# First layer's convolution in a Toom-Cook form over columns, with ScalarE rounding the split operands

## The chip, the cores and the metric

The program runs on the 8 NeuronCores of one Trainium2 chip, one image of the batch on each, with no exchange between the cores. A NeuronCore has TensorE (PE, matrix products into PSUM), VectorE (DVE), ScalarE (ACT), GpSimd (POOL) and SyncE (SP, which here issues the DMAs). The metric is the device time of the slowest core, in microseconds (us). A difference under 2% counts as no change.

## The reference

Four layers are applied to x (8, 96, 56, 56). The change is in the first one, a windowed attention whose logits come from a 7x7 convolution:

```python
qkv = einsum('oc,bchw->bohw', w_qkv, x) + b_qkv          # x is group-normalised first
qk = concatenate([q * scale, k], axis=1)                  # per head: 64 channels, 3 heads
attn = conv(qk, w_dm, 7x7, padding 3) + b_dm + bias       # 49 logits per pixel and head
attn = softmax(attn, over the 49)
out = sum_i shifted(v, i) * attn[i]                       # 7x7 window of values
out = einsum('oc,bchw->bohw', w_proj, out) + b_proj       # added to x
```

Three more layers follow (a clustering attention, a Fourier mixer with a quantised feed-forward net, a linear attention with another); the change does not touch them.

## The kernel before

**The convolution.** `layer0` keeps q and k of one head as 128 rows: 64 channels at even image rows and the same 64 at odd ones, so that four row offsets (`NJ`) cover the window's seven rows. A product makes both of a pair's logit rows at once (`2 * TAPS` = 98 outputs) for 28 row pairs of 14 columns each (392 moving columns). What is left is a one-dimensional convolution over columns with 7 taps, made with fewer products by a two-level three-way splitting: even and odd columns, and each of these again. It gives 3 groups of 3 members per head; `FILTERS` lists their short taps, 17 in all. Each short tap takes `NJ` x 3 products, since float32 operands are split into a rounded high part and a low rest (high x high, high x low, low x high): 204 products of 392 columns per head, L514.

**Who does what.** VectorE forms each member's column stream from `qk` (`streams`, L737), rounds it (L739) and takes the rest (L740); for the first head it also prepares the taps (L700, L701) between the streams. TensorE multiplies. ScalarE evacuates member 0 of each group to `base`, VectorE the other two into `logit`, adding what the groups share (`phases_out`, L754, L759, L761). The logits of a column phase lie 4 elements apart.

**After a head.** TensorE transposes its logits (`turn`, L529), VectorE takes maxima and subtracts (`shift`, L773, L774), ScalarE exponentiates (L666), VectorE sums and scales (`normalise`, L785 to L788). SP stores the weights to DRAM as a skewed image (L451) and loads them back as a banded matrix (L464), with which TensorE multiplies the values (`gather`, L555). Both go in two steps of half an image per head. A step's bands are loaded only when the gather of the other half before it has ended, since `band` has two halves and the loads are issued in order.

**What sets the order.** `layer0_order` is one list for all engines; each engine runs in its order the stages that concern it, and waits on semaphores. A PSUM bank is taken round robin: `take` waits until its last content has been moved out (`bank_read`), `full` for a product's end, `moved` for an evacuation. The last head's groups 1 and 2 run as two half-size passes (196 columns), so that the first half's softmax can start earlier. `late_weights`, a block of small VectorE operations for a later layer, is in the list behind group 1 of the first head.

## Time and profile before

| | us |
|---|---|
| three runs, fast to slow | 510.49, 512.6, 537.32 |
| the profiled execution's own time | 510.93 |
| its slowest core, first to last instruction | 509.1 (the eight: 500.4 to 509.1) |
| TensorE busy | 457.6 (90%) |
| VectorE busy | 289.8 (57%) |
| ScalarE busy | 158.3 (31%) |
| GpSimd busy | 55.8 (11%) |

The span is that of the slowest core, 6; all rows below are of this core. It runs layer 0 from 0 to 223.1 us, in which the convolution takes the stretch from 25.7 to 187.1 us; the other layers take the 286 us behind it. A busy share is an average over stages that have different limits, so the rows go by stage.

### The profile page before, as it was taken

How to read it: one execution, taken by the hardware profiler on the slowest of the kernel's cores; microseconds unless marked ns; L12 is line 12 of the kernel's file. 1: busy time of each engine (PE TensorE's matmuls, PEld its weight loads, DVE VectorE, ACT ScalarE, POOL GpSimd, SP SyncE). 2: the span in 40 equal slices, each digit the busy share in tenths (PEclk: the TensorE clock that was granted, in tenths of full speed). 3: DMA queues.
4: the chain of work that ended last, by engine and by line, in shares of the span. 5: the costliest groups of instructions: out<-in, count | busy, mean ns of one | idle time of the engine just before them, and what ended most of it. 6: DMA issues, size and time to landing. Idle time of an engine off the chain costs nothing. (4 is left out here: it accounts for less than half of the span.)

```text
span 509.1 us, 7459 instructions; the slowest of 8 cores (500.4 to 509.1 us)
## 1 busy us (share of the span) xinstructions
PE 457.6 (90%) x2837; PEld 351.3 (69%) x2837; DVE 289.8 (57%) x600; ACT 158.3 (31%) x323; POOL 55.8 (11%) x42
## 2 busy tenths in 40 slices
PE   1899998999999978689999899799989998879983
PEld 1598787777797954344878576586669996759551
DVE  3799799963693634065223414644314431997797
ACT  3520302121210212023711112413402230796395
POOL 7200403000000000006220000040000000120011
PEclk9789998999999998899958899789999999999998
DMA  8900000535035554217990071003377742000002
GB/s 219 308 17 0 1 0 1 135 112 118 1 98 149 148 153 116 70 54 200 283 315 2 1 157 34 1 28 160 137 219 160 151 92 68 2 1 3 0 15 82
DMA packets 33291, 48.50 MB, mean 95 GB/s; under 512 B 5512, under 2 KB 29032, under 8 KB 32424
## 3 DMA queue, kind: packets, MB, share of 16 engines
q1 hardware_dynamic: 32232, 46.78, 33.0%
q10 hardware_dynamic: 1024, 1.25, 0.8%
q8 instruction: 23, 0.38, 0.3%
q14 instruction: 12, 0.10, 0.1%
HBM read 30.03 MB, written 17.99 MB: 94 GB/s over the span
## 5 line engine op out<-in xcount | busy, mean ns | idle before, releaser
L514 PE MATMUL psum<-stream_high,wconv_high 128*98 128x392 f32 (+1 forms) x248 | 81.2, 327 | 0.0
L514 PE MATMUL psum<-stream_low,wconv_high 128*98 128x392 f32 (+1 forms) x248 | 80.2, 324 | 0.0
L514 PE MATMUL psum<-stream_high,wconv_low 128*98 128x392 f32 (+1 forms) x248 | 80.1, 323 | 0.0
L162 PE MATMUL psum<-small_consts 128*128 128x320 f32 x186 | 59.6, 467 | 13.1 <-DMA small_consts<-small_in 10.7
L162 PEld LDWEIGHTS psum<-small_consts 128*128 128x128 f32 x186 | 35.6, 201 | 29.3 <-DMA small_consts<-small_in 10.7
L555 PE MATMUL psum<-band,vt 112*32 112x336 f32 (+6 forms) x312 | 40.4, 642 | 7.1 <-DMA band<-image 7.1
L514 PEld LDWEIGHTS psum<-stream_high,wconv_high 128*98 128x98 f32 x248 | 41.6, 168 | 6.1 <-issue 2.2
L514 PEld LDWEIGHTS psum<-stream_high,wconv_low 128*98 128x98 f32 x248 | 41.6, 168 | 4.0
L514 PEld LDWEIGHTS psum<-stream_low,wconv_high 128*98 128x98 f32 x248 | 41.7, 168 | 3.8
L555 PEld LDWEIGHTS psum<-band,vt 112*32 112x32 f32 x312 | 22.3, 131 | 24.4 <-issue 21.3
L761 DVE TENSOR_TENSOR logit<-psum,logit 98x392 f32<-98x392 f32 (+1 forms) x16 | 11.6, 725 | 31.7 <-PE psum L514 31.4
L1653 DVE SCALAR_TENSOR_TENSOR hid<-psum,small_consts 128x384 f32<-128x384 f32 x28 | 15.6, 557 | 21.6 <-PE psum L1533 20.0
L1783 POOL CAST hq<-act 128x448 fp8e5<-128x448 f16 x14 | 10.1, 721 | 156.0 <-DVE act L1987 125.4
L621 ACT ACTIVATE xn<-psum 32x392 f32<-32x392 f32 x24 | 11.7, 489 | 46.6 <-PE psum L555 46.2
L1533 PEld LDWEIGHTS psum<-small_consts,twice 97*128 97x128 f32 x112 | 20.6, 207 | 4.3 <-issue 4.3
L1533 PE MATMUL psum<-small_consts,twice 97*128 97x192 f32 x112 | 21.4, 350 | 1.1 <-PEq L2146 1.1
L1563 PE MATMUL psum<-colin,m 128*128 128x192 f32 x112 | 19.8, 329 | 2.6 <-DMA colin<-turn 2.6
L1617 ACT ACTIVATE rowf<-psum 128x512 f32<-128x512 f32 x21 | 12.5, 597 | 30.4 <-PE psum L1546 30.4
L1563 PEld LDWEIGHTS psum<-colin,m 128*128 128x128 f32 x112 | 18.1, 190 | 3.3 <-issue 3.1
L1666 DVE TENSOR_SCALAR mirrored<-psum,small_consts 128x384 f32<-128x384 f32 (+1 forms) x14 | 8.4, 602 | 19.7 <-PE psum L1563 19.7
L1922 ACT ACTIVATE sum<-psum 128x448 f16<-128x448 f32 x42 | 19.6, 544 | 0.0
L901 POOL MEMSET val<- 1x3136 f32 x1 | 2.7, 2706 | 152.3 <-DVE pooled L1193 152.3
(266 smaller groups left out, 814.2 us busy)
## 6 DMA issues: line engine op xcount, KB each, us to landing
band<-image SPq DMA_DIRECT2D x30, 224.0 KB, 4.1
image<-prob SPq DMA_DIRECT2D x12, 392.0 KB, 4.5
turn<-rowf SPq DMA_DIRECT2D x6, 768.0 KB, 3.2
colin<-turn SPq DMA_DIRECT2D x12, 336.0 KB
m<-m_in SPq DMA_DIRECT2D x1, 3584.0 KB, 18.4
band<-image SPq DMA_DIRECT2D x12, 176.0 KB, 3.6
ma<-ma_in SPq DMA_DIRECT2D x1, 1624.0 KB, 22.3
band<-taps_in SPq DMA_DIRECT2D x1, 1372.0 KB, 12.8
```

What stands on the lines that cost most here:

```text
L162: nc.tensor.matmul(out[:, 0:WARM_COLS], s.k["ident"][:, :], s.small_consts[:, 0:WARM_COLS], start=True, stop=True)
L514: last = nc.tensor.matmul(ps(key)[0:2 * TAPS, 0:2 * pairs * QV], wconv[w][:, first:first + 2 * TAPS], rows if pairs == QC else rows[:, :, ...
L555: last = nc.tensor.matmul(ps(("av", h, yb, k))[at:at + HD, (lo - y0) * W:(hi + 1 - y0) * W], vt[:, p, HD * h:HD * h + HD], rhs, start=(i = ...
L621: return nc.scalar.activation(out, in_, ACT.Copy)
L761: nc.vector.tensor_tensor(dst, as_logits(ps(key), r), dst, ALU.add).then_inc(emptied(key), 1)
L1533: last = nc.tensor.matmul(ps(key)[:, e * HF:(e + 1) * HF], w, k["w1f"][0:C + 1, :], start=True, stop=True)
L1563: last = nc.tensor.matmul(ps(key)[:, e * HF:(e + 1) * HF], k["m2"][:, f * 128:(f + 1) * 128], colin[n % R][:, 2 * i + e, :], start=True, s ...
L1617: nc.scalar.activation(rowf[n % R][:].rearrange("p n h -> p (n h)")[:, 512 * i:512 * (i + 1)], ps(("dft1", n, i)), ACT.Copy).then_inc(empt ...
L1653: nc.vector.scalar_tensor_tensor(out=hid[n % R][:, 2 * i:2 * i + 2, :], in0=ps(key)[:, 0:2 * HF].rearrange("p (n h) -> p n h", h=HF), scal ...
L1666: folded = nc.vector.tensor_scalar(other, ps(mirror)[:, o:o + count * HF], 0.0, k["sign"][:, :], ALU.max, ALU.mult)
L1783: nc.gpsimd.tensor_copy(hq[n % 2][:, on_pool, :], act1[n % 2][:, on_pool, :], saturate=False).then_inc(hq_pool, 1)
L1922: nc.scalar.activation(sum1[n % 2][:, i, :], ps(("ff1", n, i))[:, 0:CH], ACT.Copy).then_inc(emptied(("ff1", n, i)), 1)
```

## The change

Each group of four output columns is made from seven values of a polynomial product: the column stream is evaluated at the points 1/2, 1, -1, 2, -2, 0 and infinity, and so are the taps, in two short taps per point (one at infinity). That is 13 short taps per head instead of 17, 156 products of 392 columns instead of 204. `RUNS` lists a head's seven points; of the last head, the first three (`WHOLE`) run at full size and the other four in two half-size passes.

`qk` now holds the columns by their remainder modulo 4 (`SLOT` apart), so that VectorE reads contiguous rows; ScalarE's copy into it (`placed`) writes with a step of 16 elements. VectorE forms the points' streams in `sums`, partly from `lag`, a copy of differences. **ScalarE now rounds** streams and taps, and VectorE takes the rest: every stream goes VectorE, ScalarE, VectorE. Four streams are prepared ahead (`AHEAD`), and one buffer per point holds them. Of the outputs, ScalarE writes point 1/2 into all four phases and copies points 1 and 2 to `pair`; VectorE forms sum and difference with points -1 and -2 and adds each into two phases, and adds 0 and infinity into one each. GpSimd makes the sums of taps for the points 1 and -1 at the start.

```diff
+POINTS = 7
+HALF_POINT, ONE, MINUS_ONE, TWO, MINUS_TWO, ZERO, INFINITY = range(POINTS)
+SEGMENTS = [2] * (POINTS - 1) + [1]
+RUNS = [(h, p, 0, QC) for h in range(NH) for p in range(POINTS)][:WHOLE - POINTS]
+RUNS += [(NH - 1, p, step * SQ, SQ) for step in range(STEPS) for p in range(WHOLE, POINTS)]
...
+    order = [("queries", 0), ("streams", 0), ("values", 0)] + [("streams", n) for n in range(1, AHEAD)]
+    for r, (h, p, q0, n) in enumerate(RUNS):
+        step = (r - FULL_RUNS) // (POINTS - WHOLE) if r >= FULL_RUNS else None
+        if p == AHEAD - 1 and h < last:
+            order += [("queries", h + 1)]
+        order += [("convolve", r)]
+        if r == 0:
+            order += [("values", 1)]
+        if h and p == 0:
+            order += [("turn", h - 1, i) for i in range(STEPS)] + [("normalise", h - 1, i) for i in range(STEPS)]
+            order += [("gather", h - 2, 1)] if h >= 2 else []
+        if 0 < h < last and p == ZERO:
+            order += [("gather", h - 1, 0)]
...
+        if r + AHEAD < NH * POINTS:
+            order += [("streams", r + AHEAD)]
+        if r == AHEAD:
             order += [("late_weights", 0)]
...
 # ScalarE
+                act.wait_ge(taps_summed, 1)
+                for k in range(SEGMENTS[HALF_POINT]):
+                    last = copy(short(0, HALF_POINT, k), at_point[HALF_POINT][k])
+                last.then_inc(taps_rounded, 1)
...
+                def streams(n):
+                    h, p = divmod(n, POINTS)
+                    if h == 0 and p:
+                        short_taps(p)
+                    act.wait_ge(stream_summed, n + 1)
+                    if h:
+                        full(act, ("conv", n - POINTS))
+                    copy(stream[0][:, p, 1:NT - 1, :], summed_at(p)).then_inc(stream_rounded, 1)
+                def phases_out(r):
+                    if p == HALF_POINT:
+                        if h:
+                            for t in range(len(TRG)):
+                                full(act, ("tr", h - 1, t))
+                        full(act, key)
+                        for o in range(4):
+                            last = nc.scalar.activation(phase(r, o), as_logits(ps(key), r), ACT.Identity,
+                                                        bias=s.k["bias0"][:, h:h + 1], scale=SCALE[p] / 2 ** o)
...
 # VectorE
+                def streams(n):
+                    h, p = divmod(n, POINTS)
+                    if p == 0:
+                        for c in range(4):
+                            moved(dve, ("qk", h, c))
+                    sums(h, p)
+                    if h == 0:
+                        dve.wait_ge(taps_rounded, p + 1)
+                        for k in range(SEGMENTS[p]):
+                            last = minus(short(1, p, k), at_point[p][k], short(0, p, k))
...
+                    dve.wait_ge(stream_rounded, n + 1)
+                    minus(stream[1][:, p, 1:NT - 1, :], summed_at(p), stream[0][:, p, 1:NT - 1, :]).then_inc(
+                        streams_ready, 1)
...
+                    if p in (MINUS_ONE, MINUS_TWO):
+                        link(combine(total, src, SCALE[p], difference))
+                        combine(difference, src, -SCALE[p], difference).then_inc(emptied(key), 1)
+                        for o in range(4):
+                            last = combine(out, src, factor, out)
+                        last.then_inc(combined, 1)
```

ScalarE's first instructions in layer 0, behind the group norm's square root. Before:

```order
L229 ACTIVATE small<-small 96x1
L621 ACTIVATE qk<-psum 64x7x56 x8
L621 ACTIVATE vt<-psum 112x384 x3
L657 ACTIVATE base<-psum,small_consts 98x392
L621 ACTIVATE vt<-psum 112x384 x4
```

Now:

```order
L229 ACTIVATE small<-small 96x1
L646 ACTIVATE wconv_high<-band 128x392
L646 ACTIVATE wconv_high<-second 128x392
L646 ACTIVATE qk<-psum 64x7x14x4 x8
L646 ACTIVATE stream_high<-value 128x435
L646 ACTIVATE vt<-psum 112x384 x3
```

Two roundings of taps now stand ahead of the eight copies of queries and keys, and the first stream's rounding behind them.

TensorE where the logits of the second head are transposed (`band` is the gather's matrix, `logit` the transposed one). Before, with a row of products ahead and behind:

```order
L555 MATMUL psum<-band,vt 32x112
L529 MATMUL psum<-small_consts,logit 112x98 [waits bank_read6,bank_read5,bank_read4,bank_read7,bank_read2]
L529 MATMUL psum<-small_consts,logit 112x98 x3
L529 MATMUL psum<-small_consts,logit 112x98 [waits bank_read5]
L529 MATMUL psum<-small_consts,logit 112x98 x2
```

Now:

```order
L526 MATMUL psum<-stream_high,wconv_high 98x392 [waits bank_read3,streams_ready]
...
L541 MATMUL psum<-small_consts,logit 112x98 [waits bank_read2,bank_read4,bank_read5,combined]
L541 MATMUL psum<-small_consts,logit 112x98 x3
L541 MATMUL psum<-small_consts,logit 112x98 [waits bank_read5]
...
L567 MATMUL psum<-band,vt 32x56 [waits bank_read3,bank_read2,band_ready1,bank_read1,bank_read0]
```

The gather of the first head's second half stood ahead of the transposes and now stands behind them; it waits for four banks at once, one of them bank 3, which the third head's point 1/2 has filled.

## Rows read from the trace of the kernel before

**Rows 1.** Stretches, core 6: length; busy us (instructions) by engine; clock; DMA.

```profile
25.70:78.90 53.20, 50.64 (x279) 42.66 (x278) 47.54 (x103) 9.24 (x19) 9.67 (x2) 0.97 0.01 3
78.90:136.60 57.70, 57.70 (x338) 44.06 (x338) 40.19 (x59) 10.69 (x18) 2.50 (x1) 0.97 0.31 81
136.60:187.10 50.50, 50.50 (x438) 43.23 (x437) 29.52 (x47) 9.89 (x19) 0.00 (x0) 1.00 0.45 120
```

**Rows 2.** TensorE by time: start, length, instruction, how many, idle before it.

```profile
34.50 0.41 PE L514 MATMUL psum<-stream_high,wconv_high 128*98 128x392 f32 x1
...
52.83 0.88 PE L492 MATMUL psum<-x,small_consts 97*64 97x392 f32 x4
...
78.88 0.35 PE L529 MATMUL psum<-small_consts,logit 98*112 98x98 f32 x2 [2.56 <-DVE logit L761]
...
130.02 6.67 PE L555 MATMUL psum<-band,vt 112*32 112x56 f32 x52
136.63 1.39 PE L529 MATMUL psum<-small_consts,logit 98*112 98x98 f32 x14
...
146.93 0.26 PE L514 MATMUL psum<-stream_high,wconv_high 128*98 128x196 f32 x1
...
158.77 0.73 PE L555 MATMUL psum<-band,vt 112*32 112x280 f32 x6
...
208.80 0.53 PE L555 MATMUL psum<-band,vt 112*32 112x56 f32 x6 [3.72 <-DMA band<-image]
```

**Rows 3.** VectorE by shape: line, op, tiles, count, busy us, mean ns.

```profile
L740 DVE TENSOR_TENSOR stream_low<-quarter,stream_high 128x435 fp32r<-128x435 f32 x15 | 9.6, 638 | 0.5
L759 DVE TENSOR_TENSOR logit<-logit,base 98x392 f32<-98x392 f32 x8 | 7.3, 915 | 0.0
L739 DVE CAST stream_high<-quarter 128x435 fp32r<-128x435 f32 x15 | 5.9, 393 | 0.5
L1674 DVE SCALAR_TENSOR_TENSOR hid<-psum,mirrored 128x384 f32<-128x384 f32 x13 | 7.2, 557 | 0.4
L716 DVE TENSOR_TENSOR part<-qk 128x899 f32<-128x899 f32 x3 | 3.3, 1089 | 0.0
```

**Rows 4.** ScalarE by shape, columns as in rows 3.

```profile
L615 ACT ACTIVATE xn<-x 96x1568 f32<-96x1568 f32 x2 | 5.6, 2873 | 6.7 <-DMA x<-x_in 6.7
L621 ACT ACTIVATE qk<-psum 64x392 f32<-64x392 f32 x24 | 12.0, 499 | 13.5 <-PE psum L492 13.1
L666 ACT ACTIVATE prob<-prob 112x686 f32<-112x686 f32 x6 | 4.7, 785 | 11.5 <-DVE prob L774 11.4
```

**Rows 5.** The start of layer 0 by time, four engines.

```profile
16.81 0.57 DVE L793 TENSOR_TENSOR band<-band 128x392 f32<-128x392 f32 x1
...
17.90 3.10 ACT L621 ACTIVATE qk<-psum 64x392 f32<-64x392 f32 x6 [3.10 <-PE psum L492]
...
21.81 3.54 POOL L411 TENSOR_TENSOR band<-band 128x392 f32<-128x392 f32 x3 [11.73 <-DVE wconv_low L701]
...
25.70 0.63 PE L514 MATMUL psum<-stream_high,wconv_high 128*98 128x392 f32 x1
```

**Rows 6.** VectorE's differences out of `qk`: shortest, median, longest ns, first and last start.

```profile
L737 DVE TENSOR_TENSOR quarter<-qk x6: 935/943/1729, 24.4 to 112.1; 128x435 f32<-128x435 f32 x6
```

**Rows 7.** VectorE by time: late_weights' first row, what follows it, a softmax's first row, what follows.

```profile
67.06 0.25 DVE L2162 TENSOR_SCALAR small_consts<-small_consts 128x192 f32<-128x192 f32 x1
...
75.18 0.86 DVE L759 TENSOR_TENSOR logit<-logit,base 98x392 f32<-98x392 f32 x1
...
84.12 0.56 DVE L773 TENSOR_REDUCE stat<-psum 112x8 f32<-112x392 f32 x1
...
93.94 0.86 DVE L754 TENSOR_TENSOR logit<-psum,base 98x392 f32<-98x392 f32 x1
```

**Rows 8.** SP's DMA issues by time, from the second head's softmax on.

```profile
144.60 0.89 SPq L451 DMA_DIRECT2D image<-prob  x2
149.55 4.38 SPq L464 DMA_DIRECT2D band<-image  x7
...
165.72 4.38 SPq L464 DMA_DIRECT2D band<-image  x7
...
200.06 4.37 SPq L464 DMA_DIRECT2D band<-image  x7
```

More of the change, by code:

```diff
@@ L286, in layer0_order, with run_of, pairs_before @@
+FULL_RUNS = (NH - 1) * POINTS + WHOLE
+def run_of(h, p, step=0):
+    return next(r for r, (head, point, q0, n) in enumerate(RUNS)
+                if (head, point) == (h, p) and q0 <= step * SQ < q0 + n)
+def pairs_before(r):
+    return sum(p in (MINUS_ONE, MINUS_TWO) for _, p, _, _ in RUNS[:r])
 def layer0_order():
     last = NH - 1
-    order = [("queries", 0), ("values", 0), ("streams", 0), ("streams", 1)]
-    for r, (h, g, q0, _) in enumerate(RUNS):
-        for m in range(MEMBERS):
-            if (g, m) == (1, 2) and h < last:
-                order += [("queries", h + 1)]
-            order += [("convolve", r, m)]
-            if r == m == 0:
-                order += [("values", 1)]
-            if h and (g, m) == (0, 0):
-                order += [("gather", h - 2, 1)] if h >= 2 else []
-                order += [("turn", h - 1, i) for i in range(STEPS)] + [("normalise", h - 1, i) for i in range(STEPS)]
-            if 0 < h < last and (g, m) == (2, 0):
-                order += [("gather", h - 1, 0)]
-            if r == FULL_RUNS + 1 and m == GATHER_AT:
-                order += [("gather", last - 1, 0)]
-            if r == FULL_RUNS + 2 and m == 0:
-                order += [("turn", last, 0), ("normalise", last, 0)]
-            if r == FULL_RUNS + 3 and m == 0:
-                order += [("gather", last - 1, 1)]
-        if r + 2 < NH * GROUPS:
-            order += [("streams", r + 2)]
-        if r == 1:
@@ L331, in layer0_products @@
         elif stage == "convolve":
-            keys += [("conv", h, *at)]
+            keys += [("conv", h)]
         elif stage == "project":
@@ L691, in _, with combine @@
                 mx, sm = stat[:, 0, :], stat[:, 1, :]
-                def short_taps(g, m):
-                    for k, t in enumerate(FILTERS[g][m]):
-                        if t in LATER_SUMS:
-                            dve.wait_ge(taps_summed, list(LATER_SUMS).index(t) + 1)
-                        first = (FIRST_TAP[g][m] + k) * TAP_COLS
-                        high, low = (w[:, first:first + TAP_COLS] for w in wconv)
-                        link(nc.vector.tensor_copy(high, taps(t)))
-                        last = nc.vector.tensor_tensor(low, taps(t), high, ALU.subtract)
-                    last.then_inc(taps_ready, 1)
+                def combine(out, scaled, factor, other):
+                    return nc.vector.scalar_tensor_tensor(out=out, in0=scaled, scalar=factor, in1=other,
+                                                          op0=ALU.mult, op1=ALU.add)
@@ L791, in _ @@
                 dve.wait_ge(raw_loaded, 16)
-                for t, (a, b) in FIRST_SUMS.items():
-                    link(nc.vector.tensor_tensor(taps(t), taps(a), taps(b), ALU.add))
-                short_taps(0, 0)
+                half_sums()
                 dve.wait_ge(cleared, 1)
```

294 lines of the change are left out of this document (170 added, 124 removed).

## The prediction

> **What bounds the kernel now.** I read the stretches first. From 25.7 to 187.1 us TensorE is busy for 158.8 of 161.4 us at a granted clock of 0.97 to 1.00, that is at its upper level of 2.4 GHz, while VectorE is busy for 117.2 and ScalarE for 30 [rows 1]. TensorE's rows then show that nothing hides there: 96 products of 392 columns start between 34.50 and 52.83, one each 0.191 us, and 120 products of 196 columns between 146.93 and 158.77, one each 0.099 us [rows 2]. In the first stretch VectorE is nearly full too, 47.5 of 53.2 us [rows 1], and the one TensorE gap, 2.56 us, ends with VectorE's logits [rows 2]. So TensorE bounds the convolution, and VectorE stands close behind.
>
> Behind the convolution there is a chain that no engine bounds. A half's weights are stored at 144.60, the bands' loads start at 149.55, 4.95 us later [rows 8]; from a load's first issue to the gather it takes 8.7 us (200.06 to 208.80) [rows 8, 2]. The next half's loads are issued at 165.72, once the gather begun at 158.77 is over. The last four gathers are thus strung together: from 158.77 to 208.80, 50.0 us [rows 2].
>
> **What the change takes from TensorE.** 48 products of 392 columns from each of two heads, 96 x 0.191 = 18.3 us; in the last head 96 of 196 columns, 9.5 us. Together 27.8 us. That is the gain if TensorE stays the bound.
>
> **What it gives VectorE, per head.** The streams of seven points are 23 operations of 435 contiguous values, one of 1392, and seven waits for ScalarE. An operation of 435 takes 0.61 to 0.64 us [rows 3], less some 0.08 where the next one needn't wait for it: I take 0.60. The scaled sum (SCALAR_TENSOR_TENSOR) costs no more than a plain one of its size, 0.557 for 384 values [rows 3]. 1392 values, by the 1.089 us of 899 [rows 3] and a cycle for each further one, cost 1.6. ScalarE's rounding of 435 lies between 0.499 for 392 and 0.785 for 686 values [rows 4], 0.55; with a handoff each way I take 0.7, in which VectorE stands idle, as nothing is put between from the second head on. So 13.8 + 1.6 + 4.9 = 20.3 us per head. By point: 1/2 and 2: 3.1; 1: 5.3; -1 and -2: 1.9; 0 and infinity: 2.5.
>
> Here VectorE used to round by itself at 0.393 [rows 3], against the 0.7 that the detour takes: the offloading frees an engine of 0.39 and makes it wait 0.7. The Trainium skill ("ScalarE: Activation LUTs", Rules for kernel authors) says to run simple element-wise work (its list: relu, max, min, add, mul) on VectorE and not on ScalarE. By that rule, carried over to a rounding, the 14 roundings that I find on the path below would be 4.3 us cheaper where they were.
>
> The outputs: points -1 and -2 take two contiguous operations and four that write the logits 4 elements apart; that kind costs 0.915 [rows 3]: 1.2 + 3.5 = 4.7 us, points 0 and infinity 0.85 each. 11.1 us per head. A softmax keeps its 9.8 (84.12 to 93.94), late_weights its 8.1 (67.06 to 75.18) [rows 7]. A middle head asks 20.3 + 11.1 + 9.8 = 41.2 us of VectorE; TensorE's need for it falls to some 30 for products, 3 for queries, 1.6 for transposes and 6.7 for a gather, 41 too. VectorE's chain therefore takes over wherever it also waits.
>
> **Where it waits: ScalarE's queue.** Its eight copies into `qk` now write 16 elements apart. The one row of such writing, L615 (step 14), takes 2.873 us for 1568 values, against 0.499 for 392 written densely [rows 4]: about 1.67 ns a value in place of 0.83. Eight copies then take 6.0 us, not 4.1. They stand in ScalarE's order behind the rounding of the infinity stream, so VectorE must wait for them before the next head's first stream, 5.5 us in each of two heads, with no other work ready.
>
> **The walk, head by head.** *Start.* VectorE's five half sums begin at 16.81 [rows 5] and take 3.0. GpSimd's seven sums of taps (1.2 us each, three take 3.54 [rows 5]) run beside them; while three such ran before, one VectorE difference took 1.729 instead of 0.943 [rows 6], so I add 1.5 for the five: 21.3. ScalarE rounds two taps (1.0), copies queries and keys (6.0): 28.3, where it began these copies at 17.90 before. The first stream and its tap rests take VectorE 3.6: the first product starts at 31.9, not at 25.70 [rows 5].
> *First head.* Stream 1 with its taps' rests (0.55 each) and five more tap sums: 8.5, to 40.4. Streams -1 and 2: 3.4 and 3.5, to 47.3. Stream -2 needs ScalarE's roundings, queued behind four logit phases (3.0), four copies of values (2.0) and two taps (1.0): 53.9. Stream 0: 2.9; pair -1: 4.7; infinity: 2.3, to 63.8. The wait for `qk`: 5.5. Then stream 1/2 3.1, pair -2 4.7, stream 1 5.3, late_weights 8.1: 90.5. Outputs 0 and infinity with a stream between, 3.6: 94.1. Only now can TensorE transpose the first head, begun at 78.88 before [rows 2]. **15 us late.**
> *Second head.* Stream 2, 3.1; softmax 9.8; streams and pair up to infinity 11.6; wait 5.5; then 3.1 + 4.7 + 5.3 + 3.6: 140.8 for the second transposes, 136.63 before [rows 2]. **4 us late**: here the smaller count of products has paid 11 us back.
> *From there* TensorE: transposes 1.6; the gather behind them wants bank 3, which ScalarE empties only after the transposes and a rounding: 5.5 after 140.8, at 146.3 (four phases of 0.8; between 0.6 dense and 0.92 by the strided price). Gather 6.7 [rows 2], 48 products 9.1, 72 half ones 7.1: the third gather starts at 169.2, against 158.77 [rows 2]. Its bands are there (softmax half done at 151.2, + 4.95 + 8.7 = 164.9), so TensorE's order decides.
> *The end.* From that gather to the last one 47.0 instead of 50.0, as the only work between is now gather 6.7, load 8.9, gather 6.7, load 8.9, then a gather or the last softmax, 15.8. 169.2 + 47.0 = 216.2, 7.4 after 208.80.
>
> Everything behind keeps its time. So 510.9 + 7.4 = **518.3 us** in the profiled execution's terms, which lies 1.7 under the median of the runs shown; I predict 518. The 27.8 us of products are taken off an engine that then waits.
>
> **The bounds.** Strided `qk` copies at the dense price: 3 x 1.9 us less. GpSimd's sums costing nothing: 1.5 less; phases at 0.6: 1 less; an operation at 0.57: 2.5 less. All together 507. Upwards: strided logit sums 0.1 dearer, 2; handoffs 0.15 dearer, 2; stretches at the lower clock after the new gaps, 1 to 4 (it fell to a mean of 0.97 around the 2.56 us gap [rows 1, 2]); all with half of the next rival: 528.
>
> **Rivals.**
> 1. *TensorE stays the bound* (0.10). VectorE's parts are cheaper or better covered than I hold; the products' 27.8 us come off whole: 483, or with the late start of 6 us 489. For it: 158.8 of 161.4 us busy [rows 1]. Against: VectorE's own 47.5 of 53.2 in the first stretch, to which the change adds.
> 2. *ScalarE's strided writes are free* (0.13), out of PSUM at least, for which I have no row: 508 to 512, no change.
> 3. *GpSimd holds VectorE off* (0.10). If each of the five half sums waits for a whole sum of GpSimd's, 5 x 1.2 = 6 us in place of 1.5: 523. It decides from 4 us on, since nothing covers the start. The excess of 0.79 in one of VectorE's differences [rows 6] is for it; that the neighbours were hardly longer is against. The Trainium skill ("SBUF — State Buffer", Who interferes with whom) has VectorE instructions with two SBUF inputs blocked for the whole of a GpSimd instruction that reads SBUF; taken strictly it gives this rival's time.
> 4. *The clock turns the sign* (0.12), **slower**. TensorE now stands still for 17, 9 and 4 us around both transposes (first head's last product at 77, the second's at 132). If it works at its lower level (1.2 GHz) from the second transposes to the third gather, where its order decides, the 16.2 us of products take up to twice that: 534 at most, 526 with half of it. It decides from a mean granted clock of about 0.75 there. Against: the stretch with the 2.56 us gap kept 0.97 [rows 1].
>
> The forecast has the remaining 0.55: 510 to 525 by itself.
>
> **Numbers.** 2% is 10 us, so faster means under 502, slower over 523. Faster: rival 1 and a little: 0.12. Slower: most of 4, half of 3 and a quarter of the forecast's own case, 0.30. Within: 0.58. The range from 505 to 528 leaves out rival 1 and the far end of 4.
>
> **What would show it.** The first product at 32 (rival 3: 36). VectorE idle twice for about 5 us under ScalarE's `qk` copies, of 0.84 us each (rival 2: 0.5). Roundings followed by VectorE idle of 0.6 to 0.7. Transposes at 94 and 141, the third gather at 169 right behind products, not behind a DMA. TensorE idle by some 17 us ahead of the first transposes. Wrong, if the products run without gaps, if the first transposes come before 85, or if the later layers differ.

## The result

| | before | after |
|---|---|---|
| runs, median (lowest to highest), us | 511.62 (510.49 to 537.32) | 523.36 (521.86 to 525.11) |
| profiled execution, us | 510.93 | 524.72 |
| span of the eight cores, us | 500.4 to 509.1, mean 504.7 | 510.9 to 522.7, mean 517.2 |
| first copy of the next layer (the end of layer 0), mean of the cores | 227.3 | 239.2 |
| from there to the end, mean of the cores | 277.4 | 278.0 |

The changed kernel is **slower by 2.4%**: ratio 1.0245, 95% interval 1.0207 to 1.0284 (four runs of each; one run of before, 537.32, was disturbed and is left out of the ratio). The whole difference, 11.9 us in the mean of the cores, arises in layer 0. The layers behind it take what they took. This mean over the eight cores of the profiled execution, at the next layer's first copy, is the finest gauge I have, and the experiments below use it beside the ratio.

The forecast was 518 us with "no change" as the likeliest class (0.58) and "slower" at 0.30. The time lies in the range given, 5.4 us above the forecast, and just on the slower side of the 2% bound.

### The profile page after: what moved, and what is told of

Its sections match the earlier page's. It is cut to its first block and busy times, and to the rows that moved or that the text cites. A ratio compares the mean times of both kernels' runs of the same rounds, so it can differ in the third digit from the quotient of the medians.

```text
span 522.7 us, 7089 instructions; the slowest of 8 cores (510.9 to 522.7 us)
## 1 busy us (share of the span) xinstructions
PE 443.3 (85%) x2645; PEld 329.3 (63%) x2645; DVE 289.4 (55%) x592; ACT 189.3 (36%) x365; POOL 60.1 (11%) x44
## 5 line engine op out<-in xcount | busy, mean ns | idle before, releaser
L526 PE MATMUL psum<-stream_high,wconv_high 128*98 128x392 f32 (+1 forms) x184 | 65.2, 354 | 8.3 <-DVE stream_low L756 8.3
L526 PE MATMUL psum<-stream_low,wconv_high 128*98 128x392 f32 (+1 forms) x184 | 64.3, 349 | 0.0
L526 PE MATMUL psum<-stream_high,wconv_low 128*98 128x392 f32 (+1 forms) x184 | 64.2, 349 | 0.0
L526 PEld LDWEIGHTS psum<-stream_high,wconv_high 128*98 128x98 f32 x184 | 31.7, 172 | 16.1 <-DVE stream_low L756 8.5
L567 PEld LDWEIGHTS psum<-band,vt 112*32 112x32 f32 x312 | 23.2, 136 | 27.8 <-issue 23.5
L526 PEld LDWEIGHTS psum<-stream_low,wconv_high 128*98 128x98 f32 x184 | 31.7, 172 | 5.2
L526 PEld LDWEIGHTS psum<-stream_high,wconv_low 128*98 128x98 f32 x184 | 31.6, 171 | 5.4
L1873 POOL CAST hq<-act 128x448 fp8e5<-128x448 f16 x14 | 10.1, 722 | 155.8 <-DVE act L2077 125.2
L752 DVE SCALAR_TENSOR_TENSOR logit<-pair,logit 98x392 f32<-98x392 f32 (+1 forms) x28 | 21.1, 827 | 0.2
L541 PE MATMUL psum<-small_consts,logit 98*112 98x98 f32 x42 | 6.2, 318 | 17.0 <-DVE logit L752 17.0
L646 ACT ACTIVATE qk<-psum 64x392 f32<-64x392 f32 x24 | 20.2, 841 | 0.4
L1717 ACT ACTIVATE images<-psum 96x448 f32<-96x448 f32 (+1 forms) x15 | 7.8, 527 | 34.3 <-PE psum L1667 34.2
## 6 DMA issues: line engine op xcount, KB each, us to landing
band<-taps_in SPq DMA_DIRECT2D x1, 1372.0 KB, 11.9
```

Of the source, the lines that this page charges most:

```text
L526: last = nc.tensor.matmul(ps(key)[0:2 * TAPS, 0:2 * pairs * QV], wconv[w][:, first:first + 2 * TAPS], rows if pairs == QC else rows[:, q0: ...
L567: last = nc.tensor.matmul(ps(("av", h, yb, k))[at:at + HD, (lo - y0) * W:(hi + 1 - y0) * W], vt[:, p, HD * h:HD * h + HD], rhs, start=(i = ...
L646: return nc.scalar.activation(out, in_, ACT.Copy)
L752: return nc.vector.scalar_tensor_tensor(out=out, in0=scaled, scalar=factor, in1=other, op0=ALU.mult, op1=ALU.add)
L1717: nc.scalar.activation(images[n % R][:, i:i + count, :, :].rearrange("p f h x -> p (f h x)"), ps(key)[0:C, 0:count * 2 * RP], ACT.Copy).th ...
L1873: nc.gpsimd.tensor_copy(hq[n % 2][:, on_pool, :], act1[n % 2][:, on_pool, :], saturate=False).then_inc(hq_pool, 1)
```

## The profile after

All rows are of core 3, the slowest. First stretches, as in [rows 1]: from the first product to the first transposes, to the second transposes, to the third gather (length; busy us and instructions of PE, PEld, DVE, ACT, POOL; granted clock; DMA share; GB/s).

```profile
34.00:94.30 60.30, 46.22 (x228) 36.23 (x229) 46.21 (x95) 22.71 (x41) 9.55 (x2) 0.87 0.00 1
94.30:141.90 47.60, 45.45 (x238) 33.04 (x239) 35.33 (x53) 19.48 (x28) 2.61 (x1) 0.96 0.35 98
141.90:172.30 30.40, 26.85 (x190) 22.24 (x190) 21.58 (x34) 9.62 (x16) 0.00 (x0) 0.83 0.37 104
```

In the first head TensorE is idle for 14 of 60.3 us, and so is VectorE: neither bounds by its work, a chain through VectorE and ScalarE does. TensorE's rows answer to [rows 2]: start, length, instruction, how many, idle before it and what ended it.

```profile
34.01 0.64 PE L526 MATMUL psum<-stream_high,wconv_high 128*98 128x392 f32 x1 [8.35 <-DVE stream_low L756]
...
94.33 1.04 PE L541 MATMUL psum<-small_consts,logit 98*112 98x98 f32 x5 [14.10 <-DVE logit L752]
...
106.73 0.38 PE L526 MATMUL psum<-stream_low,wconv_high 128*98 128x392 f32 x1
106.94 0.38 PE L526 MATMUL psum<-stream_high,wconv_low 128*98 128x392 f32 x1
...
141.91 2.15 PE L541 MATMUL psum<-small_consts,logit 98*112 98x98 f32 x14 [2.13 <-DVE logit L752]
147.60 6.79 PE L567 MATMUL psum<-band,vt 112*32 112x56 f32 x52 [3.54 <-ACT logit L708]
...
218.63 2.04 PE L567 MATMUL psum<-band,vt 112*32 112x56 f32 x18 [3.37 <-DMA band<-image]
```

The first product comes 8.3 us later than in [rows 5]; against [rows 2] the first transposes come 15.5 us later, the second 5.3, the last gather 9.8. The third gather, at 172.28, is 13.5 us later. Two rows in the middle tell what I had not foreseen: **a product now comes each 0.21 us** (its pitch, from one start to the next), where it was 0.191. 72 products start from 110.03 to 125.02, 0.211 each; half ones take 0.107.

At the start GpSimd sums taps at the same time as VectorE. VectorE's rows (they answer to [rows 5]), and then GpSimd's:

```profile
16.30 0.87 DVE L207 TENSOR_SCALAR small_consts<-small_consts,small 96x288 f32<-96x288 f32 x1 [1.15 <-PE psum L223]
...
18.55 1.26 DVE L752 SCALAR_TENSOR_TENSOR second<-band 128x392 f32<-128x392 f32 x1
19.85 1.26 DVE L752 SCALAR_TENSOR_TENSOR band<-band 128x392 f32<-128x392 f32 x1
21.14 1.27 DVE L752 SCALAR_TENSOR_TENSOR second<-second,band 128x392 f32<-128x392 f32 x1
22.45 0.57 DVE L752 SCALAR_TENSOR_TENSOR band<-band 128x392 f32<-128x392 f32 x1
```

```profile
19.47 1.22 POOL L423 TENSOR_TENSOR band<-band 128x392 f32<-128x392 f32 x1
20.65 1.34 POOL L424 TENSOR_TENSOR band<-band 128x392 f32<-128x392 f32 x1
```

The same sum takes 1.26 us beside GpSimd and 0.57 once GpSimd is through at 22.0. Each of the long ones starts inside a sum of GpSimd's and ends 0.42 us behind it (21.11 after 20.69, 22.41 after 21.99). VectorE's two waits for ScalarE in the first head, and ScalarE's rows at the first of them:

```profile
47.83 0.60 DVE L752 SCALAR_TENSOR_TENSOR odd<-even,second 128x435 f32<-128x435 f32 x1
52.40 1.04 DVE L756 TENSOR_TENSOR wconv_low<-band,wconv_high 128x392 fp32r<-128x392 f32 x2 [3.97 <-ACT wconv_high L646]
...
70.08 0.61 DVE L756 TENSOR_TENSOR even<-qk 128x435 f32<-128x435 f32 x1 [6.47 <-ACT qk L646]
...
72.49 0.61 DVE L756 TENSOR_TENSOR stream_low<-value,stream_high 128x435 fp32r<-128x435 f32 x1 [0.63 <-ACT stream_high L646]
```

```profile
46.94 3.13 ACT L708 ACTIVATE logit<-psum,small_consts 98x392 f32<-98x392 f32 x4
49.85 1.68 ACT L646 ACTIVATE vt<-psum 112x384 f32<-112x384 f32 x4
51.38 0.99 ACT L646 ACTIVATE wconv_high<-band 128x392 fp32r<-128x392 f32 x2
52.22 0.61 ACT L646 ACTIVATE stream_high<-odd 128x435 fp32r<-128x435 f32 x1
...
62.87 6.97 ACT L646 ACTIVATE qk<-psum 64x392 f32<-64x392 f32 x8
```

Stream -2's taps stand behind four logit phases and four copies of values; the eight `qk` copies take 7 us with VectorE idle for 6.5; a rounding costs VectorE 0.63 idle.

## The experiments

Each of the twelve kernels was profiled and timed beside the kernel before. The gauges are means over the eight cores of one profiled execution each, in us: first product, first and second transposes, third gather, first copy of the next layer. Where the start is the same (after, e1, e4, e5) the first product lies between 33.8 and 34.0, so differences of a few tenths say nothing.

| | first | 1st tr. | 2nd tr. | 3rd gather | next layer | ratio (95%) |
|---|---|---|---|---|---|---|
| before | 25.7 | 78.4 | 135.4 | 157.6 | 227.3 | 1 |
| after | 33.9 | 94.2 | 141.9 | 172.1 | 239.2 | 1.0245 (1.021-1.028) |
| e1 rows in order | 34.0 | 94.3 | 141.8 | 170.9 | 238.2 | 1.0202 (1.014-1.027) |
| e2 before, alternating rows | 25.5 | 80.9 | 141.4 | 165.6 | 236.6 | 1.0169 (1.009-1.024) |
| e3 rounding on VectorE | 34.1 | 94.6 | 140.5 | 170.0 | 237.2 | 1.0177 (1.010-1.026) |
| e4 qk copies covered | 33.8 | 93.0 | 140.8 | 170.3 | 237.6 | 1.0216 (1.014-1.030) |
| e5 covered, fills later | 33.8 | 87.9 | 136.0 | 165.5 | 232.8 | 1.0128 (1.007-1.018) |
| e6 e3 with short fills | 34.3 | 89.0 | 134.7 | 164.3 | 231.2 | 1.0103 (1.005-1.016) |
| e7 taps behind qk | 29.0 | 89.3 | 136.9 | 167.2 | 234.2 | 1.0104 (1.004-1.017) |
| e8 together | 28.7 | 82.8 | 127.0 | 151.4 | 218.0 | 0.9836 (0.978-0.990) |
| e9 strided read | 31.0 | 88.4 | 134.1 | 163.6 | 230.6 | 1.0098 (1.007-1.013) |
| e10 GpSimd behind | 30.6 | 90.8 | 138.5 | 168.5 | 235.8 | 1.0166 (1.010-1.023) |
| e11 best | 29.0 | 79.8 | 124.3 | 148.7 | 215.8 | 0.9787 (0.975-0.982) |
| e12 best, alternating | 29.0 | 80.9 | 128.7 | 154.3 | 221.9 | 0.9908 (0.988-0.994) |

By the 2% bound e5, e6, e7, e9 and e12 are no change against the kernel before; the interval of every other experiment has the bound inside it, so that they lie on neither side for sure. What the experiments decide is the difference from the changed kernel, and the times within layer 0.

My theory: VectorE's chain with its waits for ScalarE sets the first head, TensorE with dearer products what follows. The rivals: the product's pitch has another cause; the waits have slack; ScalarE's price is not the write's.

### Why a product takes 0.21 us (e1, e2)

```diff
-    rows = stream[q][:, p, j:j + NPR, k:k + QV].rearrange("p (a q) v -> p q a v", a=2)
-    matmul(ps(key)[0:2 * TAPS, 0:2 * pairs * QV], ...
+    rows = stream[q][:, p, j:j + NPR, k:k + QV].rearrange("p (a q) v -> p a q v", a=2)
+    matmul(ps(key)[0:2 * TAPS, 0:2 * pairs * QV].rearrange("t (q a v) -> t a q v", a=2, v=QV), ...
```

> The changed kernel, but the products read the 28 rows of a stream in the order in which they lie, as the kernel before did, and PSUM is written at the places that the changed kernel wants. Theory A, the alternating row order costs TensorE 0.02 us a product: the pitch of 392-column products falls from 0.211 to 0.191 us, that of 196 columns from 0.108 to 0.099; the first transposes stay at 94.3 and the second at 141.9, since VectorE sets them, with TensorE idle 5 instead of 2 us ahead of the second; the third gather comes 1.7 us earlier (48 x 0.02 + 72 x 0.01), ratio to before 1.021 instead of 1.0245. Theory B, the pitch comes from something else (clock, the taps' layout): 0.211 stays, ratio 1.0245.

And in the kernel before the opposite edit (`p q a v`, the logits taken from PSUM in that order):

> The kernel before, with one thing changed: its products read the stream's rows in the alternating order of the changed kernel, and the logits are taken from PSUM in that order. Theory A (row order costs 0.02 us a product): pitch 0.211 and 0.108 where it was 0.191 and 0.099; TensorE bounds here, so of 612 full-size products' worth, 612 x 0.02 = 12 us come on top, less what the first products at the low clock hide: ratio 1.020 to 1.024. Theory B: pitch 0.191, ratio 1.000.

The same products, first in the changed kernel with rows in order, then in the kernel before with rows alternating:

```profile
100.28 0.35 PE L526 MATMUL psum<-stream_high,wconv_low 128*98 128x392 f32 x1
100.47 0.36 PE L526 MATMUL psum<-stream_high,wconv_high 128*98 128x392 f32 x1
```

```profile
38.22 0.37 PE L514 MATMUL psum<-stream_high,wconv_low 128*98 128x392 f32 x1
38.43 0.37 PE L514 MATMUL psum<-stream_high,wconv_high 128*98 128x392 f32 x1
```

0.19 and 0.21 from start to start: the pitch goes with the order in which the moving operand's rows are read, in both kernels. Where PSUM is written, whether in step or alternating, doesn't matter. The order had been changed so that VectorE and ScalarE could treat a point's logits as one run. In the changed kernel alone the edit is worth only 1.0 us, as VectorE's chain still sets both transposes (TensorE idles 4.8 us ahead of the second on core 3). In the kernel before, where TensorE bounds, it costs 9.3 us. That is less than the 12 expected: up to the first transposes 204 products are 4.1 us dearer, but these come only 2.5 us later (80.9 after 78.4), since TensorE had idled there for VectorE's logits (2.56 us in [rows 2], 0.9 to 1.0 now).

### What the detour over ScalarE costs (e3, e6)

e3 rounds each stream by VectorE (`tensor_copy` to `stream[0]` behind its sum, a link between) in place of ScalarE's `copy`.

> The changed kernel with the streams rounded by VectorE itself (taps still by ScalarE). Theory A (the detour over ScalarE costs VectorE 0.63 idle where its own rounding would take 0.39, and some of the 3.97 us wait ahead of stream -2 is ScalarE's queue): first transposes at 89 to 91 instead of 94.3, second at 134 to 137 instead of 141.9, ratio 1.011 to 1.015. Rival (VectorE fills the detour with other work, so its own roundings come on top, 21 x 0.4 = 8 us): slower than the changed kernel, ratio 1.03 to 1.04.

Only 2.0 us came at the next layer, and the first transposes didn't move. VectorE's and GpSimd's rows of core 2 show why:

```profile
64.70 3.97 DVE L813 CAST stream_high<-value 128x435 fp32r<-128x435 f32 x1
...
88.15 5.06 DVE L813 CAST stream_high<-odd 128x435 fp32r<-128x435 f32 x1
```

```profile
62.35 6.08 POOL L428 MEMSET band<- 112x7168 f32 x1 [39.69 <-DVE wconv_low L752]
86.90 6.07 POOL L430 MEMSET band<- 112x7168 f32 x1 [18.47 <-DVE small_consts L2283]
```

Two casts of 0.39 took 3.97 and 5.06 us, and much the same on every core: both began inside a fill of the `band` buffer by GpSimd and ended 0.2 us behind it (68.67 after 68.43, 93.21 after 92.97), while VectorE's two-input operations met such fills at their usual length. The Trainium skill ("SBUF — State Buffer", Who interferes with whom) names copy, cast and tensor_scalar among the VectorE operations that can block on the port shared with GpSimd, for a whole instruction; the rows agree. So e6 cuts each fill into 16:

```diff
-                nc.gpsimd.memset(area[0][0:PR, :], 0.0).then_inc(cleared, 1)
-                pool.wait_ge(late_used, 1)
-                nc.gpsimd.memset(area[1][0:PR, :], 0.0).then_inc(cleared, 1)
+                for n in range(2):
...
+                    for i in range(16):
+                        last = nc.gpsimd.memset(area[n][0:PR, i * piece:(i + 1) * piece], 0.0)
```

> The run with VectorE's own rounding of the streams, in which each of GpSimd's two band fills is issued as 16 fills of a sixteenth (0.38 us each) instead of one of 6.08. Theory A (the hold lasts as long as one GpSimd instruction): no cast above 0.8 us where that run had 3.97 and 5.06; first transposes at 86.5 instead of 94.4, second at 132 (TensorE bound), third gather at 161, ratio 1.002. Rival (GpSimd keeps VectorE off until its whole series is done): casts of 4 to 5 us again, ratio 1.017.

On seven cores the longest cast beside the fills is now 0.70 us (row of core 3), and each fill takes 6.7 to 7.2 us in all instead of 6.08:

```profile
L817 DVE CAST stream_high<-odd x6: 387/388/704, 41.8 to 145.2; 128x435 fp32r<-128x435 f32 x6
```

On core 5 it went as the rival had it. VectorE's cast, then GpSimd's sixteen pieces:

```profile
65.01 4.58 DVE L817 CAST stream_high<-value 128x435 fp32r<-128x435 f32 x1
```

```profile
62.66 6.68 POOL L433 MEMSET band<- 112x448 f32 x16 [40.41 <-DVE wconv_low L756]
```

The cast ended at 69.59, 0.25 us behind the last of the sixteen. The pieces start each 0.41 us; on the other seven cores one of these intervals is 0.65, where the cast went through. So short fills mostly let a cast in, but do not assure it: one of the eight casts in that place was held to the end of the series, which is why core 5 reached its first transposes at 91.4, where the others had 87.4 to 89.8.

In the mean the first transposes came at 89.0 (86.5 was expected), the next layer 8.0 us ahead of the changed kernel. In the changed kernel no VectorE operation that met a fill was stretched on any core, so the cut of the fills is worth nothing by itself there. ScalarE's rounding thus costs some 8 us against VectorE's own, if the fills are mostly kept off it; left as they are, 2. The price is more than 0.63 less 0.39 a rounding. In the changed kernel the second head's queries are ready at 57.4 (core 3), but ScalarE begins its `qk` copies only at 62.87, behind the rounding of a stream for which it waited 6.24 us. Without roundings in its queue it begins them early (e3, core 2):

```profile
54.88 7.04 ACT L646 ACTIVATE qk<-psum 64x392 f32<-64x392 f32 x8 [4.09 <-PE psum L505]
```

and VectorE's waits of 3.97 and 6.47 us are all but gone in e3 and e6 alike. The offloading tied the two queues together, which costs more than the handoffs.

### The wait for qk (e4, e5, e9)

```diff
-        if p == AHEAD - 1 and h < last:
-            order += [("queries", h + 1)]
+        if (h, p) == (0, AHEAD - 1):
+            order += [("queries", h + 1)]
...
+        if 0 < h < last and p == 0:       # behind the turns and normalisations of head h - 1
+            order += [("queries", h + 1)]
...
+        if r == AHEAD - 1:                # ahead of ("streams", r + AHEAD)
+            order += [("late_weights", 0)]
...
-        if r == AHEAD:                    # behind ("streams", r + AHEAD)
-            order += [("late_weights", 0)]
```

> The changed kernel with another place for work, none added or removed: late_weights stand ahead of the second head's first stream, so that they run beside ScalarE's copies of queries and keys, and the third head's queries stand right behind the second head's transposes and softmax order. Theory A (VectorE's chain bounds the first transposes, and its waits of 6.5 and 6.4 us for these copies go whole): first transposes at 87.8 instead of 94.3, second at 133.3 (TensorE has 45.5 us of work between them) instead of 141.9, third gather at 163.7 instead of 172.3, ratio 1.008. Rival (ScalarE's queue only shifts the wait onto exponentials and roundings): under 3 us gained, ratio 1.019 or more.

The two waits went, but 1.2 us was all that the first transposes gained. VectorE, core 7, then GpSimd:

```profile
62.71 5.62 DVE L2254 TENSOR_SCALAR small_consts<-small_consts 128x192 f32<-128x192 f32 x1
```

```profile
62.15 6.08 POOL L430 MEMSET band<- 112x7168 f32 x1 [39.06 <-DVE wconv_low L758]
```

`late_weights` had been moved into GpSimd's fill, whose end its first operation awaited: 5.62 instead of 0.25, on each of the eight cores. e5 issues both fills behind `late_weights`. Besides, it puts `late_weights` ahead of the fourth product run instead of behind it, and ScalarE's two roots for it between the fourth and the fifth `qk` copy, so its gain is that of all three:

```diff
+                pool.wait_ge(late_used, 1)
                 nc.gpsimd.memset(area[0][0:PR, :], 0.0).then_inc(cleared, 1)
-                pool.wait_ge(late_used, 1)
```

> The run before with qk copies covered, in which GpSimd's fill of the bands' first half (6.08 us) is now issued behind late_weights, and ScalarE's two roots of late_weights stand between its fourth and fifth qk copy. Theory A (a GpSimd fill holds off any VectorE copy, cast or tensor_scalar that meets it until it ends: 5.62 us for a 0.25 us tensor_scalar there): no VectorE instruction over 2 us besides late_weights' own, first transposes at 87.8 where that run had 92.5 to 93.6, second at 133.3 (TensorE bound, 45.5 behind), third gather at 163.7, ratio 1.007. Rival (the 5.62 us has another cause and moves along with late_weights): first transposes at 92 to 93 again, ratio 1.02.

```profile
64.23 0.26 DVE L2255 TENSOR_SCALAR small_consts<-small_consts 128x192 f32<-128x192 f32 x1
```

The first transposes came 6.3 us earlier (87.9; expected 87.8). The second came at 136.0, not 133.3: TensorE's work between them grew from 45.5 to 48.0. On core 7 the granted clock was 0.50, the lower level (1.2 GHz), from the transposes to 100, behind 7.8 us without work:

```profile
88.80:100.00 11.20, 11.19 (x40) 0.50 0.01 1
100.00:112.00 12.00, 12.00 (x57) 0.97 0.70 186
```

(us, PE busy and instructions, clock, DMA share, GB/s.) The third head's queries, now there, ran at that level. Core 2 had 0.71 from 88 to 100 and needed 47.2 us, core 7 49.0. The changed kernel, with its 45.5, had 0.68 for only 5.7 us behind its transposes (core 3). So I put the 1.7 to 3.5 us down to the clock; no run changes the clock alone.

e9 keeps the changed kernel's order and turns the `qk` copy about: PSUM is read with the step, `qk` written in runs.

```diff
-    src = ps(("qk", h, c))[:, 0:MC * W].rearrange("p (a u e) -> p a u e", u=QV, e=4)
-    yield src[first:first + 64], qk[at].rearrange("p a e u -> p a u e")
+    src = ps(("qk", h, c))[:, 0:MC * W].rearrange("p (a u e) -> p a e u", u=QV, e=4)
+    yield src[first:first + 64], qk[at]
```

> The changed kernel; ScalarE's qk copies now read PSUM 4 elements apart and write runs of 14 neighbouring elements, in place of reading neighbours and writing 16 apart; the same values reach the same places. Theory A (the 0.84 us of a copy is the price of the write's step alone): 0.50 a copy, so 2.7 us less in each head's eight; first product at 31.3 instead of 34.0, first transposes 5.4 earlier at 88.9, second TensorE bound at 134.4, ratio 1.010. Rival (a step on either side costs the same): 0.84 a copy, ratio 1.0245. Price between the two: everything in proportion.

```profile
L646 ACT ACTIVATE qk<-psum x24: 475/492/495, 23.7 to 115.6; 64x392 f32<-64x392 f32 x24
```

0.49 us a copy instead of 0.84, **8.6 us at the next layer for two lines**: the dearest of the faults that were taken singly, though e6's 8.0 is close. The step is paid where SBUF is written, not where PSUM is read. The gains overlap, as e6, e4 and e9 all shorten the same wait for `qk`, and must not be added.

The Trainium skill ("SBUF — State Buffer", Door 1: The DMA port swizzle) says that each SBUF access that goes on to another line of 16 bytes pays a penalty; the copies that write 64 bytes apart agree, by 0.35 us for 392 values. Of PSUM the Trainium skill says there that a pattern that is not contiguous slows products down much; the permuted runs that e1 writes, 14 columns long, kept the pitch at 0.191, and ScalarE's read with a step of 4 cost nothing (0.49 against 0.499 in [rows 4]). There the measurements decide.

### The start (e7, e10)

e7 takes the two tap roundings from ahead of the `qk` copies and puts them behind (`short_taps(0)` in the first stream's stage).

> The changed kernel; ScalarE rounds the first two taps behind the first head's qk copies instead of ahead of them, so that these no longer wait for VectorE's half sums. Theory A (the start is a chain half sums, taps, qk copies, stream): qk copies from 18 to 25, first product at 28.9 instead of 34.0, and all that follows as much earlier up to the wait behind ScalarE at stream -2: first transposes at 89 to 91 instead of 94.3, ratio 1.013 to 1.018. Rival (the start has slack further on: the wait for ScalarE ahead of stream -2 or for the queries of the next head takes it back): first product earlier, first transposes at 93 to 94.3, ratio 1.022 or more.

```profile
19.35 6.78 ACT L646 ACTIVATE qk<-psum 64x392 f32<-64x392 f32 x8 [5.10 <-PE psum L505]
26.15 0.53 ACT L646 ACTIVATE wconv_high<-band 128x392 fp32r<-128x392 f32 x1
```

First product, transposes and next layer 4.9, 4.9 and 5.0 earlier: no slack anywhere behind the start. e10 adds one wait ahead of GpSimd's sums:

```diff
+                pool.wait_ge(taps_summed, 1)
                 nc.gpsimd.tensor_tensor(e1, tap[0], tap[2], ALU.add)
```

> The changed kernel; GpSimd begins its seven sums of taps only when VectorE's five half sums are done, so that the two never run together. Theory A (each VectorE sum with both inputs in SBUF takes turns with GpSimd's, 1.26 us instead of 0.57): five half sums in 3.0 instead of 5.3 us, first product at 31.7 instead of 34.0, GpSimd's sums done by 28.5, ahead of the first use; first transposes at 92.0, third gather at 170, ratio 1.020. Rival (VectorE's 1.26 us has another cause, such as the link between dependent sums): five in 5.3 us again, ratio 1.0245.

```profile
16.51 0.37 DVE L207 TENSOR_SCALAR small_consts<-small_consts,small 96x288 f32<-96x288 f32 x1 [1.15 <-PE psum L223]
...
17.99 0.57 DVE L753 SCALAR_TENSOR_TENSOR second<-band 128x392 f32<-128x392 f32 x1
...
19.80 0.57 DVE L753 SCALAR_TENSOR_TENSOR band<-band 128x392 f32<-128x392 f32 x1
```

All five at 0.57, and the group norm's L207 at 0.37 instead of 0.87: 3.3 us at the first product, where 2.3 was expected, since that operation had been held too.

### All together, and what remains (e8, e11, e12)

e8 holds the edits of e1, e5 and e7, and besides:

```diff
-    order = [...] + [("streams", n) for n in range(1, AHEAD)]
+    order = [...] + [("streams", n) for n in range(1, AHEAD + 1)]     # stream -2 ahead of run 0
...
-            order += [("gather", h - 2, 1)] if h >= 2 else []
+        if h >= 2 and p == 1:
+            order += [("gather", h - 2, 1)]
...
                 def phases_out(r):                    # VectorE
+                    if POINTS <= r + AHEAD < NH * POINTS:
+                        streams(r + AHEAD)            # the sum; the rest is taken in the stream's own stage
```

> The changed kernel with all of it: rows read in order, qk copies covered, GpSimd's fills behind late_weights, taps behind the first qk copies, stream -2 of the first head ahead of ScalarE's logit phases, the gather of the first head's second half behind the third head's second run (it waited 3.54 us for a bank), and from the second head on VectorE forms a stream's sum ahead of the outputs and takes its rest behind them, so that ScalarE's rounding (0.63 idle each) is covered. Theory A (each of the waits on the chain goes, and TensorE bounds from the first transposes): first product at 29, first transposes at 76 to 79, second 42.4 later at 119 to 121, third gather at 144 to 146, last gather 46 later at 190 to 193 where before had 208.8, ratio 0.965. Rival (a new wait of VectorE or the DMA chain takes over, from a third gather at 155 on): ratio 0.98 to 1.0.

0.9836: clearly faster than the changed kernel, and **faster than the kernel before by 1.6%**, its interval (0.978 to 0.990) below 1 but across the 2% bound. That is where the rival of the expectation stood (0.98 to 1.0), not the theory's 0.965, though no third gather came at 155: the first transposes came at 82.8, not at 76 to 79. The hold of stream -2 had only moved to stream 0, still behind the same rows of ScalarE, and TensorE needed 44.2 us from there to the second transposes, not 42.4. VectorE, core 1:

```profile
43.74 0.61 DVE L755 SCALAR_TENSOR_TENSOR lag<-lag,second 128x435 f32<-128x435 f32 x1
48.06 1.05 DVE L759 TENSOR_TENSOR wconv_low<-band,wconv_high 128x392 fp32r<-128x392 f32 x2 [3.71 <-ACT wconv_high L648]
```

e11 attacks this and the start:

```diff
+                act.wait_ge(raw_loaded, 16)          # taps of 0 and infinity ahead of the qk copies
+                for p in (ZERO, INFINITY): ... last = copy(short(0, p, k), at_point[p][k])
...
+                    for o in {2: (0,), 3: (1,), 4: (2, 3)}.get(n, ()):   # behind stream n's rounding
+                        last = nc.scalar.activation(phase(0, o), ...)
+                    if n == 5:
+                        values_out(1)
```

> The run with everything together, and on top: qk copies with the strided read, GpSimd's tap sums behind VectorE's half sums, the taps of points 0 and infinity rounded before the qk copies, the four logit phases of the first head's point 1/2 placed singly in ScalarE's gaps between roundings, and the first head's second part of values copied behind stream 0. Theory A (VectorE's chain in the first head still holds 2.3 us for qk and 3.7 us behind ScalarE's phases and values; TensorE bounds after it): first product at 25 instead of 27.3 to 30.2, first transposes at 75 to 76 instead of 81 to 84, second 43.5 later, third gather at 143 instead of 151, first copy of the next layer at 210 instead of 218.0 (mean of the cores), ratio 0.968. Rival (VectorE's own work fills the first head, the holds only shift): transposes at 79 or later, ratio 0.976 or more.

Ratio 0.9787 (0.975 to 0.982), a median of 500.75 us. The hold went (0.24 left), but the first product stayed at 29.0 instead of 25, the first transposes came at 79.8 instead of 75 to 76, and time and ratio came out where the expectation had put the rival (79 or later, 0.976 or more). VectorE on core 1:

```profile
22.56 1.17 DVE L778 TENSOR_TENSOR even<-qk 128x435 f32<-128x435 f32 x1 [3.52 <-ACT qk L650]
23.66 1.41 DVE L778 TENSOR_TENSOR value<-qk 128x435 f32<-128x435 f32 x1
25.10 1.30 DVE L774 SCALAR_TENSOR_TENSOR value<-even,value 128x435 f32<-128x435 f32 x1
26.33 1.38 DVE L778 TENSOR_TENSOR wconv_low<-band,wconv_high 128x392 fp32r<-128x392 f32 x1
```

The cheaper `qk` copies let the first stream begin at 22.56, and there stand GpSimd's delayed sums, to 27.3: four operations of about 0.6 take 1.2 to 1.4. That is 2.9 of the 4 us by which the first product was late. Two repairs, each good alone, collided. How much a further place for GpSimd's sums gives was not tried.

> The kernel of the run beside it with one thing undone: the products read a stream's rows in the alternating order of the changed kernel. Theory A (row order is worth what TensorE's share of the path is): 0.02 us times 156 products between the transposes and 48 + 36 full ones' worth up to the third gather, 4.8 us, and little ahead of the first transposes: third gather 5 us later than in the run beside it, ratio 0.009 to 0.010 higher, where the same edit alone was worth 1.0 us in the changed kernel (mean of the cores at the next layer's start). Rival (worth 1 us here too): ratio within 0.003 of the run beside it.

Next layer 6.1 us later (4.8 expected), ratio 0.012 higher, for the edit that was worth 1.0 us in the changed kernel: where TensorE bounds, its products' price counts in full.

## Why the prediction was right or wrong

| step | foreseen | measured |
|---|---|---|
| GpSimd beside the half sums | +1.5, held operations at 21.3 | five in 5.3, done at 23.0; L207 +0.5 too |
| first product | 31.9 | 34.0 |
| stream -2 held by ScalarE, ready | 53.9 | 54.0 |
| a `qk` copy; eight of them; wait for them | 0.84; 6.0; 5.5 | 0.84; 6.7 to 7.0; 6.5 and 6.4 |
| rounding, idle of VectorE | 0.7 | 0.63 |
| first transposes; TensorE idle ahead | 94.1; 17 | 94.3; 14.1 |
| second transposes; TensorE idle ahead | 140.8; 9 | 141.9; 2.1 |
| gather behind, waiting for the bank | 146.3 | 147.6 (3.54 idle) |
| 48 full and 72 half products | 9.1 and 7.1 | 10.1 and 7.8 |
| third gather | 169.2 | 172.3 |
| third to last gather | 47.0 | 46.4 |

**What held.** That most of what is saved in products is taken off an engine that then waits; where VectorE waits and for what; that the order on TensorE decides the third gather, and the chain behind keeps its length. Rivals 1 and 2 are out: the first transposes came at 94, and strided writes cost 0.84. Rival 3 was half true: three of the five sums took 1.26, held until a sum of GpSimd's (1.22 to 1.34) had ended, but not all five. Rival 4 has little share: the stretch behind the second transposes was at a clock of 0.83, above the 0.75 that it needed; the transposes there took 2.15 us and not 1.39, the gather 6.8 and not 6.7.

**What failed: the term for a product, 0.191 us, carried over from [rows 2].** The change also turns the moving operand's rows about, a line of the diff that I gave no price. Over the whole convolution, 384 full products at 0.02 and 168 half ones at 0.008 give back 9.0 of the 27.8 us that were counted as saved. At 0.211 and 0.107, the 48 and 72 products ahead of the third gather took 1.7 us more (of the 3.1 by which the third gather was later than foreseen; 1.1 came with the second transposes), and the 156 between the transposes 3.1 more; there VectorE covered it. What is more, the forecast of 9 us of idle TensorE ahead of the second transposes put its last product at 132, against 139.4. From 94.1 that is 38 us of work, where the same text counts 41 for TensorE, which leads to 135; and the measured work was 45.5. With 2.1 us of idle left, TensorE was all but the bound there as well.

**Mis-sized: GpSimd's share in the start**, 1.5 us, taken from the excess of 0.79 in [rows 6]. e10 gives it as 3.3. **The eight `qk` copies** were put at 6.0 us, though 0.84 each, the price given for them, makes 6.7; they took 6.7 at the start and 7.0 and 6.9 later, and each wait for them was 0.9 to 1.0 longer than foreseen. Of the 2.1 us by which the first product was late, 1.7 are GpSimd's and 0.7 the copies', less 0.3 that other steps took less than priced. That the first transposes still came within 0.2 us is luck: from the first product to them it took 60.3 instead of the 62.2 foreseen. Between the first product and stream -2 VectorE stood idle for no rounding at all, as other work, the tap rests among it, covered them; each had been priced at 0.7.

**The comparison itself**: I set the changed kernel's walk against core 6, 1.2 us later than the mean at the third gather and at layer 0's end. By means the loss is 11.9 us, not the 9.8 of the last gather on the two slowest cores. The profiled execution took 524.7, 6.4 above the 518.3 forecast: 2.4 of it stand at the last gather (218.6 for 216.2), 3.8 behind it, where core 3 took 304.1 us and core 6 before 300.3. In the mean of the cores that stretch is 297.8 and 297.3, so this part is a difference between cores and not the change's. The Trainium skill's rule that I weighed ("ScalarE: Activation LUTs", Rules for kernel authors: simple element-wise work on VectorE) points the right way: 4.3 us was my estimate for 14 roundings; 5.2 came at the first transposes and 8.0 at the next layer in e6, since the waits for ScalarE's queue went as well. But e3, the plain edit, gave 2.0, because of GpSimd's fills.

## What to carry over

A transformation that saves products must be priced with the order in which the remaining ones read their operand, and with the engines that feed them: of 27.8 us counted as saved here 9.0 went into dearer products and the rest did not arrive, and 23.4 us at layer 0's end (239.2 to 215.8) came back by moving waits and patterns, with the arithmetic untouched. Before an operation is moved to another engine or another time, look at what GpSimd does in that stretch, since a fill that harmed nobody held a cast and a tensor_scalar to its end. And give an edit its worth where the bound stands: row order was worth 1 us, 6 us and 9 us in three kernels.

## What the runs showed of the hardware

- A product of 392 columns, read as 28 rows of 14: 0.191 us a piece with rows in order, 0.211 with rows alternating between the two halves of the stream (196 columns: 0.098 and 0.107). Writing PSUM in the alternating order costs nothing.
- ScalarE, PSUM to SBUF, 64x392 values: 0.49 us with a step of 4 elements on the reading side and runs of 14 written, 0.84 with a step of 16 elements on the writing side.
- VectorE, a two-input operation of 392 values in SBUF beside a two-input operation of GpSimd: 1.26 instead of 0.57; beside a GpSimd fill its usual length. The casts and the tensor_scalar that met a fill waited for its end: 3.97, 5.06 and 5.62 us for 0.39, 0.39 and 0.25. Fills of a sixteenth, one behind the other, held a cast for 0.3 us at most on seven cores; on one it took 4.58 us, to the end of the series.
